# A new timetable for the side steps of pipelined attention, with the router's logits in fp32

### What is the reference?

```python
def attention(q, kv):                       # B=8 batches, S=512, D=256, DKV=192, 4 heads of 64
    qh, kh, vh = heads(q @ Wq.T), heads(kv @ Wk.T), heads(kv @ Wv.T)
    attn = softmax(einsum('bhqd,bhkd->bhqk', qh, kh) * 64 ** -0.5)
    return merge(einsum('bhqk,bhkd->bhqd', attn, vh)) @ Wo.T + bo

def moe(x):                                 # 4096 tokens, E=8 experts, hidden 1024, top 2
    probs = softmax(ln(x, router_ln_scale, router_ln_bias) @ router_w.T + router_b)
    topw, topi = top_k(probs, 2)            # weights scaled to sum to 1
    y_e = gelu(ln(x, ln_scale_e, ln_bias_e) @ w1_e.T + b1_e) @ w2_e.T + b2_e
    return sum over the two experts of topw * y_e

x = x + tanh(g_xattn) * attention(layernorm(x), ctx)
x = x + tanh(g_ffn) * moe(layernorm(x))
```

### Which lines change?

The side steps get other units, each step whole and ahead of the weighing: before, v0 and v1 stood in units 10.5 and 11.5, now they stand in 12 and 14; the order of the steps changes with it. On ScalarE, work that needs nothing of the unit's side step now comes ahead of its copy. One of the two scalings of w1 moves from POOL to ScalarE. zT is copied once, in fp32, and the logits are 8 fp32 matmuls and no longer 24 in f16; POOL's subtraction for zT is gone. POOL's order within a batch changes too: ctx_low comes between the two xT subtractions, and the scatter stays last.

```diff
@@ -130,8 +130,7 @@
         o_n = [late[:, 1024 * (1 + i):1024 * (2 + i)].rearrange("p (j d) -> p j d", j=NT_TOK) for i in range(2)]
         oT_hi = late[:, 3072:3584].bitcast(F16).rearrange("p (c s) -> p c s", c=DC)
         oT_lo = late[:, 3584:4096].bitcast(F16).rearrange("p (c s) -> p c s", c=DC)
-        zrT_hi = late[:, 4096:4608].bitcast(F16).rearrange("p (c s) -> p c s", c=DC)
-        zrT_lo = late[:, 4608:5120].bitcast(F16).rearrange("p (c s) -> p c s", c=DC)
+        zrT = late[:, 4096:5120].rearrange("p (c s) -> p c s", c=DC)
         x2 = late[:, 5120:6144].rearrange("p (j d) -> p j d", j=NT_TOK)
         hid = late[:, 0:2048].rearrange("p (m n) -> p m n", n=2 * TILE)
...
@@ -253,64 +252,62 @@
         PRE = ["xT0", "xT1", "k0", "k1", "q0", "q1", "v0", "v1"]
         POST = ["oT0", "oT1", "out0", "out1", "zT0", "zT1", "logits", "prefix"]
-        UNIT_OF = {"oT0": 1, "oT1": 1.5, "xT0": 2, "out0": 2.5, "xT1": 3, "out1": 3.5, "k0": 5, "k1": 6, "q0": 7, "q1": 8,
-                   "zT0": 9.5, "zT1": 10, "v0": 10.5, "v1": 11.5, "logits": 12, "prefix": 15.5}
+        UNIT_OF = {"xT0": 0, "oT0": 1, "oT1": 1, "out0": 2, "out1": 3, "xT1": 4, "k0": 5, "k1": 6, "q0": 8, "zT0": 9, "zT1": 9,
+                   "q1": 10, "logits": 11, "v0": 12, "v1": 14, "prefix": 15}
+        UNIT_IN_FIRST = {**UNIT_OF, "xT0": 2, "xT1": 3}
         BOTH = list(UNIT_OF)
-        AT = {"ctx_high": 0, "z_norm": (7, 7, 8, 8), "gap": 14, "w1_high": (4, 5), "x_stats": (6, 7, 8, 9), "x_norm": (13, 13, 14, 14),
-              "z_stats": (3, 3, 4, 4), "o_norm": (5, 9, 14)}
+        AT = {"ctx_high": 2, "z_norm": (7, 7, 8, 8), "gap": 14, "w1_scale": 3, "w1_high": (5, 6), "x_stats": (6, 7, 7, 8), "x_norm": (11, 11, 11, 12),
+              "z_stats": (3, 3, 4, 4), "o_norm": (5, 9, 13)}
         X_AHEAD = 2
-        ROUTE = {(12, 3): (0, 1, 2, 3, 4, 5), (13, 0): (6,), (13, 1): (7,), (13, 3): (8, 9, 10, 11), (14, 2): (12,),
-                 (14, 3): (13,), (15, 0): (14,), (15, 1): (15, 16)}
+        ROUTE = {(12, 0): (0, 1, 2), (12, 1): (3, 4, 5), (13, 0): (6, 7), (13, 1): (8, 9, 10, 11), (14, 1): (12,), (15, 0): (13, 14), (15, 1): (15, 16)}
         NEEDS = {"q0": "xT1", "logits": "zT1", "out0": "oT1"}
-        TURNED = ("xT", "zT")
-
-        TURNED_STEPS, OWN_STEPS = 4 * B - 2, 12 * B + 2
+        TURNED_STEPS, OWN_STEPS = 2 * B, 12 * B
+        FREED_BY = {"xT": turned_copied, "zT": zT_copied}
+        READY_BY = {"xT": turned_lo, "zT": zT_copied}
...
@@ -646,10 +643,10 @@
                 pool.wait_ge(stage_hi, n + 1)
                 pool.tensor_tensor(w1_lo[:, cols], stage[s][:, :], w1_hi[:, cols], ALU.subtract).then_inc(stage_lo, 1)
-            def w1_scale(n, s):
-
-                pool.wait_ge(stage_in[s], (n // 2 + 1) * 16)
-                pool.tensor_scalar(stage[s][:, :], stage[s][:, :], W_SCALE, None, ALU.mult).then_inc(stage_scaled, 1)
+            def w1_scale(n):
+
+                pool.wait_ge(stage_in[0], (n // 2 + 1) * 16)
+                pool.tensor_scalar(stage[0][:, :], stage[0][:, :], W_SCALE, None, ALU.mult).then_inc(stage_scaled[0], 1)
             def scatter(b):
...
@@ -663,10 +660,9 @@
             def turned_low(step):
-                dst_hi, dst_lo = {"xT": (xT_hi, xT_lo), "zT": (zrT_hi, zrT_lo)}[step.kind]
                 pool.wait_ge(turned_hi, step.k + 1)
                 pool.wait_ge(turned_copied, step.k + 1)
-                pool.tensor_tensor(dst_lo[:, step.half, :], turned[step.half], dst_hi[:, step.half, :], ALU.subtract).then_inc(turned_lo, 1)
+                pool.tensor_tensor(xT_lo[:, step.half, :], turned[step.half], xT_hi[:, step.half, :], ALU.subtract).then_inc(turned_lo, 1)
             pool.wait_ge(pads_ready, 1)
...
@@ -682,31 +678,28 @@
             def batch(b, par):
                 final = b == B - 1
-                if not final:
-                    ctx_low(b + 1)
-                    if b > 1:
-                        residual(b - 1)
-                w1_scale(b * 2, 0)
-                w1_scale(b * 2 + 1, 1)
                 if final:
+                    w1_scale(b * 2)
                     residual(b - 1)
                     w1_low(b * 2, 0)
                     w1_low(b * 2 + 1, 1)
                     scatter(b - 2)
-                for step in steps_of(b):
-                    if step.kind == "xT":
-                        turned_low(step)
+                    scale_of_z(b - 1)
+                    return
+                if b > 1:
+                    residual(b - 1)
+                w1_scale(b * 2)
+                turned_steps = [step for step in steps_of(b) if step.kind == "xT"]
+                turned_low(turned_steps[0])
+                ctx_low(b + 1)
+                turned_low(turned_steps[1])
                 if b > 0:
                     scale_of_z(b - 1)
-                if not final:
-                    w1_low(b * 2, 0)
-                    w1_low(b * 2 + 1, 1)
-                for step in steps_of(b):
-                    if step.kind == "zT":
-                        turned_low(step)
+                w1_low(b * 2, 0)
+                w1_low(b * 2 + 1, 1)
                 if b + X_AHEAD < B:
                     scale_of_x(b + X_AHEAD)
-                if b > 1 and not final:
+                if b > 1:
                     scatter(b - 2)
             over_batches(pool, batch)
...
@@ -760,12 +753,14 @@
                     return
                 act.wait_ge(side_mm, step.n + 1)
                 c, src = step.half, bank_m[step.bank]
-                if step.turned:
-                    act.activation({"xT": xT_hi, "zT": zrT_hi}[step.kind][:, c, :], src, ACT.Copy).then_inc(turned_hi, 1)
+                if step.kind == "xT":
+                    act.activation(xT_hi[:, c, :], src, ACT.Copy).then_inc(turned_hi, 1)
                     wait(act, turned_lo, step.k - 1)
-                    act.activation(turned[step.half], src, ACT.Copy).then_inc(turned_copied, 1)
-                elif step.kind in ("oT", "zT"):
-                    act.activation((oT_hi if step.kind == "oT" else zrT_hi)[:, c, :], src, ACT.Copy).then_inc(side_hi, 1)
+                    act.activation(turned[c], src, ACT.Copy).then_inc(turned_copied, 1)
+                elif step.kind == "zT":
+                    act.activation(zrT[:, c, :], src, ACT.Copy).then_inc(zT_copied, 1)
+                elif step.kind == "oT":
+                    act.activation(oT_hi[:, c, :], src, ACT.Copy).then_inc(side_hi, 1)
                 elif step.kind == "v":
                     act.activation(v_hi[par][:, 2 * c:2 * c + 2, :, 0:HD], src.rearrange("p (j h d) -> p j h d", j=2, h=HEADS), ACT.Copy, scale=1.0 / W_SCALE).then_inc(side_hi, 1)
                 else:
...
@@ -828,13 +823,12 @@
                     act.wait_ge(pT_mm, g + 1)
                     wait(act, pv_mm, g - 1)
                     act.activation(pT_hi[t], bank_t[t], ACT.Copy).then_inc(pT_hi_done, 1)
-                    for step in steps_of(b):
-                        if step.taken == u:
-                            side(step, b - 1 if step.name in POST else b + 1, 1 - par)
                     if u == AT["ctx_high"] and not final:
                         ctx_high(b + 1)
                     if first and u == 0:
                         normalise_x(1, range(NT_TOK))
+                    if u == AT["gap"] and not first:
+                        gap(b - 1)
                     if u in AT["x_norm"] and b + X_AHEAD < B:
                         normalise_x(b + X_AHEAD, tiles_at("x_norm", u))
                     if u in AT["z_norm"] and not first:
...
@@ -842,14 +836,18 @@
                     for s in range(2):
                         n = b * 2 + s
+                        if s == 1 and u == (0 if final else AT["w1_scale"]):
+                            act.wait_ge(stage_in[1], b * 16 + 16)
+                            act.activation(stage[1][:, :], stage[1][:, :], ACT.Copy, scale=W_SCALE).then_inc(stage_scaled[1], 1)
                         if u == (s if final else AT["w1_high"][s]):
-                            act.wait_ge(stage_scaled, n + 1)
+                            act.wait_ge(stage_scaled[s], b + 1)
                             act.activation(w1_hi[:, n * H:(n + 1) * H] if isinstance(n, int) else w1_hi[:, bass.ds(n * H, H)],
                                            stage[s][:, :], ACT.Copy).then_inc(stage_hi, 1)
+                    for step in steps_of(b):
+                        if step.unit == u:
+                            side(step, b - 1 if step.name in POST else b + 1, 1 - par)
                     if final and 0 <= u - W2_FIRST_UNIT < AFTER_EVEN:
                         w2_high(u - W2_FIRST_UNIT)
-                    if u == AT["gap"] and not first:
-                        gap(b - 1)
             def gap(b):
...
@@ -996,10 +992,7 @@
                 elif kind == "logits":
                     for j in range(NT_TOK):
                         toks = slice(j * P, (j + 1) * P)
-                        pairs = []
```

(57 more changed lines are left out.)

### What did one profiled run look like?

One profiled execution on the slowest core, in us unless ns is written; L12 is line 12 of the kernel. 1 busy time (PEld: TensorE's weight loads), 2 busy tenths in 40 slices (PEclk: granted clock), 3 DMA queues, 4 the chain that ended last, 5 costly groups with the idle time before them and its releaser, 6 DMA issues.

```text
span 826.1 us, 22790 instructions
## 1 busy us (share of the span) xinstructions
PE 721.2 (87%) x7172; PEld 586.0 (71%) x7173; DVE 621.2 (75%) x1519; ACT 439.2 (53%) x873; POOL 374.8 (45%) x339
## 2 busy tenths in 40 slices
PE   3799989898988986656879899999999999999993
PEld 1367767666666665444668789877898989999983
DVE  3488898989898988885588877656777777777771
ACT  3388878788888874743634233333333333333330
POOL 4264656979697878405053233211213422233332
PEclk9699999999999998757999999999999999999997
DMA  7533526373727172655253232222265323233322
GB/s 181 140 82 119 143 83 168 110 192 100 204 84 205 48 206 97 186 171 171 81 169 66 41 52 47 50 35 41 35 185 115 54 48 51 42 47 51 51 27 27
DMA packets 67567, 82.71 MB, mean 100 GB/s; under 512 B 7072, under 2 KB 61600, under 8 KB 67296
## 3 DMA queue, kind: packets, MB, share of 16 engines
q1 hardware_dynamic: 53968, 63.44, 27.7%
q0 software_dynamic: 13520, 18.23, 13.0%
HBM read 44.25 MB, written 29.00 MB: 89 GB/s over the span
## 4 chain that ended last, share of the span: by engine, by line
PE 60%; DVE 17%; ACT 7%; DMA 6%; issue 6%; POOL 2%; DVEq 1%; SPq 0%; ACTq 0%; POOLq 0%
PE psum L945 52%; PE psum L1029 4%; DVE arena L1388 3%; DVE neg_max L1515 2%; PE psum L969 2%; DMA stage<-in_w2T 2%; DMA rows_r<-expert_rows 2%; ACT arena L816 2%; PE psum L1094 1%; DVE arena L1415 1%; DVE late L1561 1%; DMA acc_rows<-v_y,y_idx 1%; ACT rows_w L786 1%; DVE v_z L1544 1%; ACT rows_b L786 1%
## 5 line engine op out<-in xcount | busy, mean ns | idle before, releaser
L945 PE MATMUL psum<-v_z,w_hi 128*128 128x256 f16 (+1 forms) x1280 | 205.3, 266 | 10.4 <-ACT late L882 6.2
L945 PE MATMUL psum<-arena,late 128*128 x1728 | 196.1, 274 | 7.2 <-DVE v_y L1587 2.7
L882 ACT ACTIVATE late<-psum,b_s 128x256 f32<-128x256 f32 (+1 forms) x320 | 124.5, 452 | 146.5 <-PE psum L945 146.0
L945 PEld LDWEIGHTS psum<-arena,late 128*128 128x128 f16 x1728 | 169.4, 98 | 28.3 <-issue 8.1
L945 PE MATMUL psum<-v_z,w_lo 128*128 128x256 f16 (+1 forms) x640 | 169.5, 265 | 0.0
L945 PEld LDWEIGHTS psum<-v_z,w_hi 128*128 x1280 | 115.7, 99 | 32.2 <-issue 12.5
L729 POOL DMA_INDIRECT out<-v_y,y_idx x40 | 63.9, 1597 | 147.4 <-DVE v_y L1587 105.8
L729 POOL DMA_INDIRECT acc_rows<-v_y,y_idx x32 | 51.8, 1618 | 158.4 <-DVE v_y L1587 141.5
L816 ACT ACTIVATE arena<-psum,neg_max 128x512 f32<-128x512 f32 x128 | 88.7, 693 | 30.9 <-DVE neg_max L1515 30.3
L1561 DVE TENSOR_TENSOR late<-late 128x512 f16<-128x512 f32 x144 | 99.3, 693 | 4.7
L1388 DVE TENSOR_TENSOR arena<-psum,arena 128x512 f16<-128x512 f32 x128 | 87.3, 682 | 11.0 <-ACT arena L830 10.8
(11 more groups left out here) (229 smaller groups left out, 1154.2 us busy)
## 6 DMA issues: line engine op xcount, KB each, us to landing
arena<-arena SPq DMA_DIRECT2D x96, 128.0 KB, 2.4
rows_r<-expert_rows SPq DMA_DIRECT2D x32, 260.0 KB
stage<-in_w1T SPq DMA_DIRECT2D x16, 512.0 KB
stage<-in_w2T SPq DMA_DIRECT2D x16, 512.0 KB
arena<-in_x SPq DMA_DIRECT2D x8, 512.0 KB, 4.3
late<-in_x SPq DMA_DIRECT2D x8, 512.0 KB, 5.1
acc_rows<-late SPq DMA_DIRECT2D x8, 512.0 KB, 2.9
arena<-in_ctxT SPq DMA_DIRECT2D x8, 384.0 KB, 5.5
```

The source lines that it names most:

```text
L882: last = act.activation(hid[:, m, cols], bank_h[m][:, cols], ACT.Gelu, bias=b1_s[:, bass.ds(e * HC + 2 * m + i, 1)], scale=1.0 / W_SCALE)
L945: last = pe.matmul(dst, a, b_, start=start and i == 0, stop=stop and i == len(pairs) - 1)
```

### What were the times without the change?

| | |
|---|---|
| time, median of 3 runs | 837.03 us (829.74 to 837.37) |
| profiled execution | 827.84 us, span 826.1 us, granted TensorE clock 0.948 |
| busy, whole span | PE 721.2, DVE 621.2, ACT 439.2, POOL 374.8 us |
| busy in 120 to 180 us | PE 55.65, DVE 53.75, ACT 51.74, POOL 47.26 of 60 us, clock 1.00 |
| busy in 360 to 400 us | PE 25.62, DVE 26.59, ACT 16.64, POOL 12.73 of 40 us, clock 0.68 |
| chain that ended last | PE 60%, DVE 17%, ACT 7%, DMA 6%, issue 6% |

### What was predicted before the run?

No single engine bounds steady batches; load is uneven, TensorE full in one stretch, VectorE nearly so in routing. Terms -2.6 + 1.3 + 0.5 - 0.4 = -1.2 us a batch, about -7 us over six, give 830 us, range 819 to 841.

### What happened to the run time?

New time over old: 1.0123, so slower.

The changed kernel takes 844.04 us (median of 4 runs, 842.98 to 846.1), the kernel before 834.46 us (4 runs, 829.74 to 837.37): a ratio of 1.0123, 95% interval 1.0063 to 1.0184. It is slower by about 1.2%. The two profiled executions lie further apart, 841.2 against 826.1 us.

What follows compares the result with a forecast made beforehand.

Steps and rivals of the forecast that it cites:

- mostly off the path: POOL, busy 13.66 of 15.00 us, loses a scaling and two subtractions; no term for this in the sum.
- The v steps in the routing stretch: Units 12 and 14: both v steps use idle TensorE there; -2.6 us a batch, +1.3 back for VectorE's subtractions.
- ScalarE's free work ahead of its copies: Side copies on ScalarE: free work ahead of them fills its waits for TensorE, perhaps -0.4 us a batch.
- The fp32 logits: Unit 11: fp32 logits cost more than the f16 ones, estimated +0.5 us a batch.
- The last batch: Last batch waits on w2 loads and the plan; tail swaps a subtraction for slower logits: 0.
- The rival of the forecast: Unit 7: POOL turns xT1 before scaling z, so ScalarE stalls about 1 us a batch, eating the gain: 841 us.

### Why was the prediction wrong?

The forecast was 830 us in a range of 819 to 841, with faster as the likeliest outcome (0.43) and slower by over 1% at 0.16. The kernel became 1.2% slower, 844.04 us (834.46 before). In this part a unit's time runs from its lo subtraction on VectorE to the next unit's, and a batch's from that of its unit 0 to that of the next batch's. The batches are counted from 0, and single operations are read from one profiled execution of each kernel. The forecast took a steady batch of the kernel before as about 40.5 us long; it is 39.5.

**The main cause.** In four of the eight batches VectorE stands still in the middle of the routing (the choice of each token's two experts) while POOL adds the residual. A multiplication of 128x32 values that takes 0.19 us takes 2.83 to 2.96 us there, and ends 0.05 to 0.06 us after POOL's operation each time. The whole chain of the attention hangs on VectorE at that point, so unit 13 takes 5.9 to 6.1 us; it took 2.3 before the change, and 2.6 in the new timetable without the stall. That is 3.3 us a batch, some 13 of the 17.2 us that batches 2 to 5 lost. With nothing but a wait added, by which POOL begins its residual only behind the routing, the kernel took 833.13 us, 10.9 us less than the 844.04 (some 8 us by the ratios to the kernel before, 1.0123 and 1.0022). With the residual cut into four operations, and no wait, it took 839.09 us, and unit 13 took 4.2 us. The Trainium skill, page "SBUF — State Buffer", section "SBUF: two separate sides", says that VectorE and GpSimd share a port pair which is an exclusive lock held for the whole instruction, also against a VectorE operation with two SBUF inputs when GpSimd's reads SBUF. The trace agrees beside the residual: the multiplication that took 2.85 us ended 0.06 us behind a residual of 2.38 us, and the stalls were shorter when that came in pieces. Beside POOL's scaling it does not agree with "the whole instruction": an operation with two SBUF inputs ended 1.09 us into a scaling of 2.79 us.

**Which part of the change did it.** The forecast held that POOL loses a scaling and two subtractions, "mostly off the path", and put that at nothing; the new order of POOL's work it did not price at all. That step failed. It asked only whether POOL's results would come in time, and not what POOL's instructions do to VectorE when they run. Before, the sends of the routed rows filled POOL until 192.45 us, 39.5 us into the batch, and behind them stood the subtraction for the context, which waits for ScalarE; the routing ended at 191.92. After, with the smaller load, the sends end at 189.99, 33.8 us into the batch. The subtraction stands later, and the residual follows the last send at once, at 190.00, in the middle of the routing. With the context's copy and its subtraction put back in their old places, and POOL's load as small as in the change, the kernel took 831.3 us, level with the kernel before (ratio 0.9989, 0.996 to 1.0019), and the multiplication was back at 0.19 us. So the new order was needed for the loss. By the traces the smaller load had its part: with sends that end 39.5 us into the batch the residual could begin only about where the routing ends (39.6 us in the kernel with the wait). That is an estimate, as the new order with POOL's old load was not run.

**The v steps in the routing stretch.** The forecast let 2.6 us leave the TensorE-bound part and 1.3 come back, a gain of 1.3 us a batch. It was mis-sized on both sides. With the stall removed, units 0 to 11 of a batch take 30.14 us against 29.82, and units 12 to 15 take 9.97 against 9.66. Taking 0.9 us for the logits off the first, the units that lost both v steps gave only 0.6 us, not 2.6; the units that got them grew by 0.3 us, not 1.3. I read a fully busy TensorE as the only limit, while VectorE (13.24) and ScalarE (12.81 of 15.00 us) were nearly as full there. The chain of waits over the first 30 us of a batch shows what took over: of these TensorE holds 23.1 us before and 16.8 in the kernel with POOL's wait, ScalarE 4.0 and then 5.4, VectorE 2.0 and then 5.4 (sums of the chain's rows in the batches from 152.96 and 154.35 us). Which of the moved steps did this was not separated. The gain of ScalarE's free work ahead of its copies, 0.4 us, is within this and was not measured alone.

**The fp32 logits.** Forecast +0.5 us a batch, measured about 0.9: TensorE spends 1.70 us on them and not 0.61, and with half of the fp32 matmuls left out the unit fell from 3.51 to 2.61 us and the batch from 40.11 to 39.32 (39.48 before the change). The kernel then took 828.25 us. That is level with the kernel before (ratio 0.9988, 0.9963 to 1.0013). So the timetable without the stall and with cheaper logits is not ahead of the old one by a clear margin.

**The last batch.** Forecast 0, with the expert tiles behind it. It is 6.3 us shorter in the profile (54.91 to 48.63), and the expert tiles are 2.0 us longer, for which no cause was found. Part of the 6.3 us is the same mechanism the other way round. In the kernel before, two operations of VectorE on 8 values a partition took 1.01 and 2.28 us at the start of the last batch, and take 0.17 each now. The first ended with POOL's scaling at 314.11, the second 0.03 us behind POOL's residual. Both timelines, start us, us, before and then after:

```profile
313.13 1.01 DVE L1453 CAST left<-cnt_i 128x8 f32<-128x8 int32 x1
314.09 2.34 POOL L625 TENSOR_TENSOR late<-late,tanh_bo 128x1024 f32<-128x1024 f32 x1
314.18 2.28 DVE L1454 TENSOR_SCALAR weight<-left 128x8 f32<-128x8 f32 x1
```

```profile
332.81 0.17 DVE L1441 CAST left<-cnt_i 128x8 f32<-128x8 int32 x1
333.02 0.17 DVE L1442 TENSOR_SCALAR weight<-left 128x8 f32<-128x8 f32 x1
```

After the change POOL's residual meets an operation of batch 6 instead (2.32 us for 0.16), and that batch takes 43.0 us for 40.0. The chain of waits of the kernel before had the second one as a row of 2.29 us; it was a sign of this cost, and I passed over it. In the kernel with POOL's wait the stalls came back there (2.31 and 2.06 us), and the last batch took 53.64 us; that is the larger part of why the wait won back less than the steady batches gained. What else shortened the last batch was not separated.

**The rival of the forecast**, z scaled too late by POOL and ScalarE waiting in unit 7, did not come: that unit takes 2.1 us, before 3.0. The kernel did get slower, as the rival had it, but for another reason.

TensorE's half clock (1.2 of 2.4 GHz) for a while behind the stalls is a consequence of them: the granted clock was 0.56 in the 4 us behind a stall in which TensorE had been busy 2.07 of 4 us, and it was 0.96 over 60 to 300 us after the change, 1.00 in the kernel with POOL's wait. By the lengths of the units it adds some 0.8 us to the first unit of two batches (2.50 and 2.56 us for 1.74).

### What carries over to other kernels?

When an engine off the path can stall the engine on the path, as GpSimd did VectorE here, moving its work in time is a change of the path: lay the timelines of the two side by side, and keep GpSimd's large SBUF operations away from chains of small VectorE operations on SBUF. A row in which an operation of a few elements takes microseconds is the sign to look for, also in the profile before. A wait or an order on the idle engine can be faster than letting it run, but it moves the collision; look where it lands.

### What did the runs show of the hardware?

- VectorE operations on a few SBUF values a partition were held until the POOL operation beside them ended: 2.85 us for 0.19 with two inputs, and 2.32 us for 0.16 with one input (a scalar addition on 128x4 values, ending at 326.79) beside a residual from 324.42 to 326.77 us.
- In the routing they did not stall beside POOL's indirect sends: they took 0.19 us while sends of 0.96 us ran. That does not hold everywhere: in the expert tiles a copy of 128x8 values took 0.42 us, for 0.16 at the median, beside a send of 1.59 us. VectorE's operations that read PSUM were not held up: the lo subtraction kept its 0.68 us at the median and 0.69 at most, also inside a residual (from 194.46 us, with the residual at 194.03 to 196.37, in the kernel with POOL's wait).
- The stall is not always POOL's whole instruction. Beside POOL's scaling (128x1024, 2.79 us, in the trace from 192.47 to 195.26) the operation behind the long one took 0.86 us for 0.19 and ended at 193.56, 1.09 us into the scaling, and the next one with two inputs took its 0.19 us at 193.59. In all four batches it ended 1.08 or 1.09 us into the scaling. POOL's records are rough at their starts, so the 1.09 is less certain than that it came out the same each time.
